# Attention weights of two neighbouring tiles masked in one instruction, in place, and handed over in pairs

**Trace summary.** One profiled execution on the slowest core, in us unless ns is written; L12 is line 12 of the kernel. 1 busy time (PEld: TensorE's weight loads), 2 busy tenths in 40 slices (PEclk: granted clock), 3 DMA queues, 4 the chain that ended last, 5 costly groups with the idle time before them and its releaser, 6 DMA issues. The chain is left out here.

```text
span 1656.6 us, 35082 instructions
## 1 busy us (share of the span) xinstructions
PE 1194.7 (72%) x9467; PEld 694.7 (42%) x9468; DVE 1071.2 (65%) x2757; ACT 429.6 (26%) x796; POOL 654.6 (40%) x756
## 2 busy tenths in 40 slices
PE   1999999999999422188888646655666654497885
PEld 0444444444444211045545135554555544343341
DVE  8765766766766534255453558988989887735644
ACT  2534444444444310022222000000111111342420
POOL 2665634655400000122221057777777777000000
PEclk9999999999999655589989855665566557698997
DMA  9744654654542024255442877887888888202222
GB/s 356 234 154 127 185 173 129 199 176 133 178 147 81 26 77 20 77 170 168 163 152 95 246 233 241 245 242 225 255 261 261 269 262 266 90 26 76 98 79 77
DMA packets 146137, 276.46 MB, mean 167 GB/s; under 512 B 33626, under 2 KB 47231, under 8 KB 146092
## 3 DMA queue, kind: packets, MB, share of 16 engines
q1 hardware_dynamic: 107468, 160.77, 30.0%
q0 software_dynamic: 28720, 98.25, 20.1%
q10 hardware_dynamic: 9904, 16.92, 3.5%
HBM read 230.29 MB, written 45.60 MB: 167 GB/s over the span
## 5 line engine op out<-in xcount | busy, mean ns | idle before, releaser
L387 PE MATMUL sums_ps_agg<-xs,sums_adj 128*128 128x512 f16 x1024 | 387.0, 378 | 40.1 <-DVE xs L462 33.9
L1874 PE MATMUL att_ps_out<-att_rows,att_weights 128*64 128x65 f32 x4608 | 275.9, 299 | 189.1 <-DVE att_weights L1843 98.5
L388 PE MATMUL sums_ps_agg<-xs,sums_adj 128*128 128x512 f16 x1024 | 387.2, 378 | 0.0
L1782 POOL DMA_INDIRECT att_rows<-row_d,att_idx x288 | 320.7, 1114 | 112.9 <-issue 70.7
L1874 PEld LDWEIGHTS att_ps_out<-att_rows,att_weights 128*64 128x64 f32 x4608 | 241.4, 206 | 224.2 <-DVE att_weights L1843 158.4
L1834 DVE TENSOR_TENSOR att_higher<-att_t_bc,att_rows 128x512 f32<-128x512 f32 x288 | 198.1, 688 | 0.5 <-issue 0.2
L1843 DVE TENSOR_TENSOR att_weights<-att_higher,att_edges 128x512 f32<-128x512 f32 x288 | 194.3, 685 | 0.0
L390 PE MATMUL sums_ps_deg<-sums_one,sums_adj 128*128 128x1 f16 x1024 | 169.3, 165 | 0.0
L387 PEld LDWEIGHTS sums_ps_agg<-xs,sums_adj 128*128 128x128 f16 x1024 | 98.6, 96 | 165.7 <-issue 35.9
L302 ACT ACTIVATE sums_begun<-sums_slot_row,sums_leads 32x128 f16<-32x128 f32 x320 | 100.4, 388 | 210.4 <-PE sums_ps_row L369 165.5
L1393 PE MATMUL node_ps_wh<-w,node_x_t 128*128 128x512 f32 x256 | 154.7, 696 | 0.0
(11 more groups left out here) (352 smaller groups left out, 1407.8 us busy)
## 6 DMA issues: line engine op xcount, KB each, us to landing
sums_adj_in<-in_adj_t_dram SPq DMA_DIRECT2D x64, 1024.0 KB, 5.7
att_t_bc<-trow_d ACTq DMA_DIRECT2D x64, 256.0 KB
row_d<-row_all SPq DMA_DIRECT2D x8, 1056.0 KB, 7.0
xs<-in_x_dram SPq DMA_DIRECT2D x8, 1024.0 KB, 12.9
rel_d<-sums_zeros SPq DMA_DIRECT2D x8, 1024.0 KB, 7.8
agg_d<-sums_agg SPq DMA_DIRECT2D x8, 1024.0 KB, 5.0
node_parts<-agg_d SPq DMA_DIRECT2D x32, 256.0 KB
node_parts<-in_x_dram SPq DMA_DIRECT2D x32, 256.0 KB
```

The source lines that it names most:

```text
L387: nc.tensor.matmul(ps_agg[:, i, :], block_t, xs[:, j, 0:F], start=(j == 0), stop=False)
L388: nc.tensor.matmul(ps_agg[:, i, :], block_t, xs[:, j, F:2 * F], start=False, stop=(j == NT - 1))
L1782: gp.indirect_dma_start(rows[:, i, :], None, k.row_d, bass.IndirectOffsetOnAxis(ap=idx[half][:, i - begin:i - begin + 1], axis=0), bounds_ ...
L1874: last = nc.tensor.matmul(ps_out[at:at + DH, (DH + 1) * p:(DH + 1) * (p + 1)], weights[:, i, h, :], rows[:, i, (DH + 1) * h:(DH + 1) * (h ...
```

**Old kernel.**

| what | value |
|---|---|
| median of 3 executions | 1660.61 us (1657.05 to 1663.97) |
| the profiled execution, its own time | 1658.44 us |
| its span in the profile | 1656.6 us |
| the attention stage: first gather starts, last masking ends | 962.8 us, 1422.8 us |
| VectorE, masking (`weights`), 288 instructions | 194.3 us busy, 685 ns each |
| VectorE, larger factor (`higher`), 288 | 198.1 us busy, 688 ns each |
| GpSimd, gathers, 288 | 320.7 us busy, 1114 ns each |
| TensorE, matmuls of the stage, 4608 | 275.9 us busy |
| DMA busy share within the stage | 0.78 to 0.87 |

**Reference program.**

```python
Wh = jnp.einsum('nf,hfd->hnd', x, W)                      # 8 heads of 64
e_src = jnp.einsum('hnd,hd->hn', Wh, a1)
e_dst = jnp.einsum('hnd,hd->hn', Wh, a2)
e = jax.nn.leaky_relu(e_src[:, :, None] + e_dst[:, None, :], 0.2)
e = jnp.where(adj[None] > 0, e, NEG)
att = jax.nn.softmax(e, axis=-1)
h = jnp.einsum('hnm,hmd->hnd', att, Wh)
```

**Modification.** The tile `higher` is gone: the larger factor is written straight into `weights`, and one instruction of 128 x 1024 multiplies two neighbouring tiles by their edges, in place. VectorE now raises two tiles, then masks the two before them; within a half of 8 tiles the order is raise 0, 1, 2, 3, mask 0-1, raise 4, 5, mask 2-3, raise 6, 7, mask 4-5, mask 6-7. TensorE gets `made` in steps of two. The ring of edges grows from 4 to 8 tiles.

```diff
-        edges = sb("edges", [P, 4, DS], u16)
-        higher = sb("higher", [P, 4, H, DS])
+        EDGES = RING // 2
+        edges = sb("edges", [P, EDGES, DS], u16)
...
-                        edges[:, i % 4, :].rearrange("p (w b) -> p w b", b=BITS),
+                        edges[:, i % EDGES, :].rearrange("p (w b) -> p w b", b=BITS),
...
-                        higher[:, i % 4, :, :],
+                        weights[:, i, :, :],
...
                 def mask(i):
-                    dve.wait_ge(higher_ready, RING * turn + i + 1)
+                    b = i % EDGES
+                    dve.wait_ge(higher_ready, RING * turn + i + 2)
                     nc.vector.tensor_tensor(
-                        weights[:, i, :, :], higher[:, i % 4, :, :],
-                        edges[:, i % 4, :].unsqueeze(1).broadcast_to([P, H, DS]),
-                        ALU.mult).then_inc(made, 1)
-
-                raise_(begin)
-                for i in range(begin, begin + RING // 2):
-                    if i + 1 < begin + RING // 2:
-                        raise_(i + 1)
-                    mask(i)
+                        weights[:, i:i + 2, :, :], weights[:, i:i + 2, :, :],
+                        edges[:, b:b + 2, :].unsqueeze(2).broadcast_to([P, 2, H, DS]),
+                        ALU.mult).then_inc(made, 2)
+
+                for i in range(begin, begin + RING // 2, 2):
+                    raise_(i)
+                    raise_(i + 1)
+                    if i > begin:
+                        mask(i - 2)
+                mask(begin + RING // 2 - 2)
```

**Effect.** New time over old: 1.0229, so slower.

| | before | changed |
|---|---|---|
| median of 6 executions, us | 1658.95 (1653.82 to 1663.97) | 1696.29 (1692.43 to 1704.63) |
| ratio, 95% interval | | 1.0229 (1.0195 to 1.0264) |
| span of the profiled execution, us | 1656.6 | 1694.3 |
| gathers: first start, last start, us | 962.8, 1411.2 | 963.9, 1452.7 |
| last sums copied out of PSUM, us | 1423.8 | 1464.8 |

The change costs 37 us. The loss arises between the first gather and the last: the two are 448.4 us apart before and 488.8 us after, 40.4 us more. The stage starts 1.1 us later, and from the start of the last gather to the last copy it takes 12.6 us before and 12.1 us after. What follows the last copy took 232.8 us before and 229.5 us after in the two profiled executions, so about 3 us come back there; TensorE's granted clock in that stretch was 0.88 before and 0.90 after. Whether the clock is the reason was not tested.

A forecast was written before the change was run, and what follows sets the result against it. The prediction took GpSimd to bound the attention stage, with VectorE's 9 us saving becoming idle time. It added about 2 us at the stage's end to 1660.6 us, giving 1662.5 us, range 1656 to 1668 us.

The forecast's parts named there:

- GpSimd sets the pace of the stage: Attention stage: GpSimd's gathers, their issue and index copies fill 443 us of the 454 us window; VectorE only follows.
- VectorE's saving turns into idle time: VectorE in the attention stage: masking two tiles at once saves about 9 us, which becomes idle time since arrivals pace it.
- The gathers stay as long as they are: GpSimd's gathers in the attention stage: 315.5 us of the 454 us window, with no term for their getting longer.
- The end of the stage: After the last gather: VectorE about 1.2 us more, TensorE 0.96 us more, less 0.3 us saved, about +2 us.
- A late slot does not hold GpSimd: Ring slots: freed some 10 us after a gather starts, wanted again about 25 us later, so GpSimd does not feel later handing over.
- The strongest way to the other side: Attention stage: VectorE's lag behind the gathers, not the arrivals, sets the pace; all 9 us come back, giving 1652 us.

**Why the prediction was wrong.**

**GpSimd sets the pace of the stage: right.** The prediction took VectorE, busy nearly throughout, for a follower and GpSimd's row of gathers for the limit. The changed kernel shows it: VectorE's maskings shrank by 22 us of records, and yet the time from the first gather to the last rose by 40.4 us, because the gathers themselves grew by 45.8 us.

**VectorE's saving turns into idle time: right in kind, wrong in what it was compared with.** The prediction reckoned 9 us less work that would become idle time. The next instruction now starts 1.14 us after a pair's masking, where two single ones took 2 x 0.61 us, so the saving is 0.08 x 144 = 11.5 us. VectorE's wait for arrivals rose by 43 us, most of it because the gathers came more slowly.

**The gathers stay as long as they are: wrong, and this is the step that failed.** The prediction took their 1114 ns as a constant of GpSimd's own work and asked only whether GpSimd would wait for a late slot. They went to 1273 ns, 45.8 us for all 288. GpSimd's index copies gave back 5.1 us (16.9 to 11.8), which leaves 40.7 us; the stage's gathers took 40.4 us longer from first to last. Some 3 us came back after the stage, and the kernel went from 1658.95 to 1696.29 us. The forecast's sum of 1662.5 us has no term for this at all. That it named a slight slowdown is luck: it expected it at the end of the stage, and none arose there.

**The main cause**: a gather that GpSimd starts while VectorE runs an instruction with two inputs in SBUF is held until that instruction ends, and then takes 0.95 us. The change made such an instruction nearly twice as long, 1.22 us instead of 0.68 us. In the changed kernel the 71 gathers that started during a masking lost 54.4 us, before the change 77 of them lost 12.7 us. Three runs show it. With the same long maskings, but the larger factor read from PSUM, so that one input is in SBUF, 87 gathers started during a masking and lost 0.1 us together, and the kernel took 1660.83 us. With the pair's masking alone split back into two instructions of 512, all else as changed, it took 1671.22 us. With a masking of four tiles at once the longest gather took 3.08 us, against 2.05 us in the changed kernel, and the kernel 1743.27 us; part of that further loss is GpSimd's wait for ring slots.

The Trainium skill, "SBUF — State Buffer", section "Who interferes with whom", says that a VectorE instruction with two SBUF inputs contends with a GpSimd instruction that reads SBUF, because the second input comes through a read interface that the two share. Its section "SBUF: two separate sides" says that whoever starts first keeps it for the whole instruction. For VectorE's instructions the traces agree: gathers that start just before a masking take 1.01 to 1.04 us (1203.68 before 1203.73 us), one that started 0.09 us after a masking of 128x1024 took 2.00 us. For the gather's side they do not: the masking that starts at 1203.73 us, in the first moments of a gather of 1.01 us, takes 0.69 us as ever. The section "Who interferes with whom" reports a probe in which a `tensor_tensor` did not stall a DMA issued from GpSimd; this kernel's indirect gather is held by one, and here the measurement decides. What a gather has to read in SBUF is its indices; that this read is what must wait was not measured by itself. GpSimd's small index copy, which reads SBUF too, is held in the same way (below).

**The order, too, moved the gathers: not foreseen.** About a third of the loss, 12 us, stayed with the masking split, and working in place alone cost nothing (ratio 0.9999, 0.9980 to 1.0018). So it lies in raising two tiles and masking two, or in handing over in pairs. It appears as longer gathers (1157 ns), not as waiting, and again with gathers that start during a masking: 92 of them lose 24.7 us, against 12.7 us before the change. Before the change VectorE's 1.34 us for a tile nearly equals GpSimd's 1.00 + 0.30 us for a gather, and in the stretch looked at gathers start just before a masking and lose only 0.01 to 0.04 us. With raise, raise, mask, mask that step is lost. This reading fits the timelines but no run tests it by itself.

**The end of the stage: +2 us forecast, about nothing found.** From the last gather's start to the last copy it took 12.6 us before and 12.1 us after. The later handing over of the last pair is likely there, but something else made up for it: before the change VectorE trailed the arrivals at the end and began to raise the last tile 9.6 us after its gather had started, and after it, with more idle time, 6.2 us.

**A late slot does not hold GpSimd: right.** The idle time before the gathers is 112.9 us in both kernels. The part of it put down to TensorE is 24.6 us before and 26.6 us after; only with four tiles handed over at once did it grow much, to 41.7 us.

**The strongest way to the other side** was named as a gain of 9 us because VectorE sets the pace. No run supports it. The range of 1656 to 1668 us had no room for an influence of VectorE's instructions on GpSimd's, though the trace of before held a sign of it: more than half of the gathers took 1.00 to 1.04 us, others up to 1.50 us and one 3.52 us, among them the one of 1.50 us that started 0.05 us after a masking at 1409.32 us.

**What to carry to other kernels.**

When GpSimd's gathers set the pace, look at how far their durations spread, and set each long one beside what VectorE was doing when it started. Merging VectorE instructions with two SBUF inputs saves a fixed cost on VectorE (0.08 us a pair here) and can lengthen GpSimd's work by much more (up to 1 us for a gather); put one of the inputs in PSUM, or keep such instructions short. Neither is a gain by itself: with the input in PSUM this kernel was as fast as before the change (ratio 0.9985, 0.9962 to 1.0008), and with each masking cut in halves too (1.0017, 0.9990 to 1.0044). A step that two engines have fallen into may be part of the kernel's speed, and a change of order may break it without any new wait appearing; that is the likely reading of the 12 us here, and no run shows it by itself.

**What the hardware showed that was not expected.**

- An indirect gather on GpSimd ends 0.95 us after the end of the two-input VectorE instruction that it started beside, whatever that one's length: seen with 128x512 (a gather of 1.50 us), 128x1024 (2.00 and 1.57 us) and 128x2048 (1.90 us). All 220 gathers of the kernel before and all 165 of the changed kernel that start at least 0.05 us after its beginning fit within 0.1 us. Of those that start closer to it most run freely, but a few are held for longer than one instruction, up to 3.52 us.
- Only the start counts. A gather that has started is not slowed by a masking that starts 0.05 us later (1.01 us). In the kernel before 42 gathers started beside nothing and had a masking or larger factor start during them; the longest took 1.02 us.
- GpSimd's small index copy of 128x8 is held too. Beside nothing it takes 0.19 to 0.24 us. All 32 copies of the kernel before that start during a masking or a larger factor, and all 19 of the changed kernel, end 0.12 to 0.16 us after VectorE goes on, as this one of the kernel before does (1213.48 + 0.13 = 1213.61). Beside the maskings with one input in PSUM 16 copies took 0.19 to 0.21 us. Fewer copies met such an instruction after the change, and together the copies took 11.8 us, against 16.9 us.

```profile
1212.88 0.69 DVE L1834 TENSOR_TENSOR att_higher<-att_t_bc,att_rows 128x512 f32<-128x512 f32 x1
1213.09 0.52 POOL L1775 COPY att_idx<-index 128x8 int32 x1
1213.48 0.68 DVE L1843 TENSOR_TENSOR att_weights<-att_higher,att_edges 128x512 f32<-128x512 f32 x1
```
